# Recurrent stage: three TensorE jobs in other gaps, the plain base ahead of the transposed one, two copies on ScalarE

## What was changed

Of the front's jobs, the k norm (`ks`) stands three sections later, the stacking of v (`vst`) one section later. The group norm's squares product and the roots behind it leave section 0 and 1 of the tail, and stand in the back of the next turn, between the pairs and the first z. ScalarE and not VectorE copies the stacked values and the gate `gT` out of PSUM; the copies come after the four copies into `ari`. VectorE builds the plain base `inv` before the transposed one, with one wait more per half.

```diff
-                ("qs", "A"), ("ks", "A"), ("vst", "V"), ("g2", "V"), ("b", "V")]
+                ("qs", "A"), ("ks", "A"), ("vst", "A"), ("g2", "A"), ("b", "V")]
...
@@ TensorE, front
                 per_half("qs", const("ones16"), hsq["q"])
                 yield 11
+                yield 12
+                yield 13
                 pe.wait_ge(s_hsq.sem, s_hsq.at(t, 2))
                 per_half("ks", const("ones16"), hsq["k"])
-                for k in range(12, 16):
-                    yield k
+                yield 14
+                yield 15
+                yield 16
 
                 free("vst")
...
                 last.then_inc(s_job.sem, s_job.up())
-                yield 16
                 yield 17
                 project("g2", [w_up["g2"]], [tg[:, :]])
...
+            def group_squares(t):
+
+                pe.wait_ge(s_ysq.sem, s_ysq.at(t, 1))
+                for h in range(2):
+                    last = mm(ps[:, 7, COLS * h:COLS * h + COLS], ones64, ysq[:, h, :], start=True, stop=True)
+                last.then_inc(s_gvar.sem, s_gvar.up())
...
@@ TensorE, back, behind the pairs
                 give_way()
+                if t:
+                    group_squares(t - 1)
...
-                pe.wait_ge(s_vst.sem, s_vst.at(t, 0))
+                pe.wait_ge(took["A"].sem, took["A"].at(t, taken["vst"][1], back=1))
                 pe.wait_ge(s_invsb.sem, s_invsb.at(t, LEVELS - 1))
...
@@ ScalarE, front
                 last.then_inc(s_feat.sem, 1)
+                ready("vst")
+                f(v_st[:, :, :, :].rearrange("p a g d -> p (a g d)"), bank("vst"), ACT.Copy
+                  ).then_inc(took["A"].sem, took["A"].up())
+                ready("g2")
+                f(gT[:, :, :], halves(bank("g2")), ACT.Copy).then_inc(took["A"].sem, took["A"].up())
                 yield 18
...
+            def group_roots(t):
+
+                act.wait_ge(s_gvar.sem, s_gvar.at(t, 1))
+                f(ystd[:, :, :], halves(ps[:, 7, :]), ACT.Ln, bias=eps_gn, scale=1.0 / RD).then_inc(s_lngn.sem, s_lngn.up())
+                act.wait_ge(s_lngn.sem, s_lngn.at(t, 1))
+                f(ystd[:, :, :], ystd[:, :, :], ACT.Exp, scale=-0.5).then_inc(s_gstd.sem, s_gstd.up())
...
@@ VectorE, front, ahead of bonus
-                ready("vst")
-                ve.tensor_copy(v_st[:, :, :, :].rearrange("p a g d -> p (a g d)"), bank("vst")
-                               ).then_inc(took["V"].sem, took["V"].up())
-                dve.sem_inc(s_vst.sem, 1)
-
-                ready("g2")
-                ve.tensor_copy(gT[:, :, :], halves(bank("g2"))).then_inc(took["V"].sem, took["V"].up())
                 ready("b")
...
@@ VectorE, back, base
-                    ve.tensor_tensor(inv[:, p, :], am[:, p, 6, :], wide("low0", n=n), ALU.mult)
+                    ve.tensor_tensor(inv[:, p, :], am[:, p, 6, :], wide("low0", n=n), ALU.mult
+                                     ).then_inc(back_step.sem, back_step.up())
+                    dve.wait_ge(back_step.sem, back_step.at(t))
+                    ve.tensor_tensor(inv[:, p, :], inv[:, p, :], wide("eye64", n=n), ALU.add).then_inc(s_first.sem, s_first.up())
                     ve.tensor_tensor(invT[:, p, :], am[:, p, 0, :], wide("low0t", n=n), ALU.mult
                                      ).then_inc(back_step.sem, back_step.up())
                     dve.wait_ge(back_step.sem, back_step.at(t))
-                    ve.tensor_tensor(inv[:, p, :], inv[:, p, :], wide("eye64", n=n), ALU.add).then_inc(s_first.sem, s_first.up())
                     ve.tensor_tensor(invT[:, p, :], invT[:, p, :], wide("eye64", n=n), ALU.add
                                      ).then_inc(s_base.sem, s_base.up())
```

More of the change, by code:

```diff
@@ L217, in recurrent_phase @@
             "kk", "kk_squared", "log_decay", "decays", "r_times_k", "features"))
-        s_adec, s_vst = sig("a_r_decayed", 1), sig("v_stacked", 1)
+        s_adec = sig("a_r_decayed", 1)
         s_xsq, s_h, s_hsq, s_cut = sig("xn_squared", 1), sig("h", 1), sig("qk_squared", 2), sig("parts", 2)
@@ L227, in recurrent_phase @@
         s_store = sig("s_stored", 1, 32)
-        front_step, back_step, tail_step = sig("dve_front_step", 15), sig("dve_back_step", 5), sig("dve_tail_step", 2)
+        front_step, back_step, tail_step = sig("dve_front_step", 15), sig("dve_back_step", 7), sig("dve_tail_step", 2)
         s_base = sig("transposed_base", 2)
@@ L528, in tail @@
                 yield 0
[L529 to L532, removed]
+                if t == NT - 1:
+                    group_squares(t)
                 for k in range(1, 6):
@@ L643, in front @@
                 f(hsq["k"][:, :, :], hsq["k"][:, :, :], ACT.Exp, scale=-0.5).then_inc(s_rqk.sem, 1)
-                for k in range(12, 18):
+                for k in range(14, 18):
                     yield k
@@ L661, in back @@
                 give_way()
+                if t:
+                    group_roots(t - 1)
                 for lev in range(LEVELS - 1):
@@ L684, in tail @@
                 yield 0
[L685 to L688, removed]
+                if t == NT - 1:
+                    group_roots(t)
                 for k in range(1, 6):
```

## The program it belongs to

```python
r, k, v = xr @ W_r, xk @ W_k, xv @ W_v
a = sigmoid(a0 + xa @ a1 @ a2);  g = sigmoid(xg @ g1) @ g2
kk = normalised(k * k_k);        k = k * (1 + (a - 1) * k_a)
# per step and head (4 heads of 64), decay = exp(-exp(w))
S = S * decay + (S @ -kk) outer (kk * a) + v outer k
y = S @ r
y = (y - mean(y)) / sqrt(var(y) + EPS) * ln_w + ln_b
y = y + sum(r * k * r_k) * v
s = (y * g) @ W_o
```

## The kernel as it stood

| | |
|---|---|
| median of 3 runs | 2574.46 us (2572.38 to 2587.06) |
| profiled execution | 2576.95 us, span 2575.2 us |
| PE / DVE / ACT busy, share of the span | 93% / 74% / 50% |
| recurrent stage | up to about 1010 us |
| window 457.30 to 517.30 (about a turn) | PE 56.14 us, DVE 48.31, ACT 22.75; granted clock 0.97 |
| window 517.30 to 577.30 (the next) | PE 55.81 us, DVE 49.40, ACT 23.62; granted clock 1.00 |
| window 482.00 to 483.00 | granted clock 0.50 |

### One profiled run, no edit

How to read it: one execution, slowest core, us unless ns; L and a number is a source line. 1 busy time by engine, 2 the same in 40 slices (tenths; PEclk the granted TensorE clock), 3 DMA queues, 4 the chain that set the end, 5 groups by cost and what they waited for, 6 DMA issues and landing times. The chain is left out here.

```text
span 2575.2 us, 69340 instructions
## 1 busy us (share of the span) xinstructions
PE 2402.3 (93%) x28064; PEld 1739.9 (68%) x28064; DVE 1913.8 (74%) x3774; ACT 1276.1 (50%) x1940; POOL 189.4 (7%) x362
## 2 busy tenths in 40 slices
PE   5999999999999995899999999999999999999999
PEld 4777777777777775233333333333379999999999
DVE  6877778888788873788988988888656565665655
ACT  3334334333333330256667667666755454545454
POOL 0000000000000002121111011011350000000000
PEclk9999999999999997699999999999999999999999
DMA  2001000001101001122112112110210101010100
GB/s 80 15 23 31 23 23 23 23 23 27 27 25 25 23 18 34 30 79 58 34 35 67 27 41 54 32 51 10 86 64 21 41 21 40 23 39 24 37 25 24
DMA packets 144242, 90.24 MB, mean 35 GB/s; under 512 B 74688, under 2 KB 136768, under 8 KB 143872
## 3 DMA queue, kind: packets, MB, share of 16 engines
q1 hardware_dynamic: 141008, 79.92, 11.3%
q0 software_dynamic: 1840, 6.03, 0.7%
q10 hardware_dynamic: 1152, 0.79, 0.1%
HBM read 57.02 MB, written 29.36 MB: 34 GB/s over the span
## 5 line engine op out<-in xcount | busy, mean ns | idle before, releaser
L1406 DVE TENSOR_REDUCE a_mx<-ps 128x1 f32<-128x512 f32 (+3 forms) x1152 | 689.0, 655 | 110.1 <-PE ps L1239 57.0
L1382 ACT ACTIVATE a_pt<-ps 128x1024 f32<-128x1024 f32 (+3 forms) x640 | 540.4, 897 | 312.3 <-PE ps L1257 311.9
L1278 PE MATMUL ps<-a_pt,a_v_st 128*32 128x512 f32 (+3 forms) x2560 | 304.9, 549 | 1.1 <-POOL a_pt L1192 1.0
L1974 DVE TENSOR_TENSOR e_h_lo<-v_all,e_h_hi 128x512 fp32r<-128x512 f32 x208 | 151.5, 729 | 157.6 <-ACT e_h_hi L1824 154.7
L1257 PE MATMUL ps<-arena 64*128 64x512 bf16 (+7 forms) x1280 | 199.0, 355 | 18.7 <-ACT a_pt L1382 9.8
L1234 PE MATMUL ps<-arena 64*128 64x512 bf16 (+3 forms) x640 | 199.0, 370 | 16.7 <-DMA arena<-q_scratch 11.0
L1257 PE MATMUL ps<-a_qa,a_ka 64*128 64x512 bf16 (+7 forms) x1280 | 186.3, 349 | 15.3 <-ACT a_pt L1382 10.4
L1234 PE MATMUL ps<-a_ka,a_qa 64*128 64x512 bf16 (+3 forms) x640 | 186.1, 350 | 2.4 <-DVE a_mx L1406 1.1
L1822 ACT ACTIVATE v_all<-ps 128x512 f32<-128x512 f32 x176 | 104.4, 593 | 127.8 <-PE ps L1710 126.4
L1234 PEld LDWEIGHTS ps<-arena 64*128 64x128 bf16 x640 | 58.7, 96 | 160.8 <-DVE a_mx L1406 129.2
L1234 PEld LDWEIGHTS ps<-a_ka,a_qa 64*128 64x128 bf16 x640 | 57.6, 94 | 143.9 <-DVE a_mx L1406 124.3
(11 more groups left out here) (336 smaller groups left out, 5619.8 us busy)
## 6 DMA issues: line engine op xcount, KB each, us to landing
v_all<-o_scratch SPq DMA_DIRECT2D x256, 32.0 KB
o_scratch<-a_o_sb SPq DMA_DIRECT2D x31, 256.0 KB, 2.5
q_scratch<-r_q_part SPq DMA_DIRECT2D x192, 32.0 KB, 1.5
k_scratch<-r_k_part SPq DMA_DIRECT2D x192, 32.0 KB, 1.5
a_ka<-k_scratch SPq DMA_DIRECT2D x192, 32.0 KB, 1.8
a_qa<-q_scratch SPq DMA_DIRECT2D x192, 32.0 KB, 1.9
arena<-k_scratch SPq DMA_DIRECT2D x180, 32.0 KB, 1.9
arena<-q_scratch SPq DMA_DIRECT2D x180, 32.0 KB, 1.8
```

Of the source, the lines that this page charges most:

```text
L1278: last = mm(po[32 * h:32 * h + 32, off:512], v_st[b][:, j, h, :], pt[h // 2][g % 2][:, h % 2, off:512], start=(j == 0), stop=(j == 4 * qc ...
L1382: nc.scalar.activation(pt[x][g % 2][:, :, off:512], sc[x][:, :, off:512], ACT.Exp).then_inc(s_p[x], 1)
L1406: ve.tensor_reduce(mx[:, place_of(h0):place_of(h0) + heads, qt, kc], pm[:, k % RING, 0:heads * width].rearrange("p (h w) -> p h w", h=head ...
L1974: ve.tensor_tensor(lo[dst][:, o:o + 2, :], tmp[m % 2][:, :, :], hi[dst][:, o:o + 2, :], ALU.subtract).then_inc(s_lo.sem, s_lo.up())
```

## Expected

The prediction took TensorE to bound the recurrent stage's sixteen turns of about 60 us. Savings of 0.4 us in each of 14 full turns, about 6 us, and 1 us at the last turn gave 2567 us, range 2555 to 2578.

## On the chip

Run time went down by 0.83%.

The changed kernel took 2556.19 us (median of 6 runs, 2553.89 to 2561.96), the kernel before 2576.94 us beside it (6 runs, 2572.38 to 2587.36): a ratio of 0.9917, with a 95% interval of 0.9894 to 0.994. That is 20.8 us less, where the sum had made about 7. Most of the gain did not come for the reasons in the sum. The profiled execution took 2554.16 us.

The account below looks back on a forecast made before the run.

Parts of the forecast that it names:

- the sum: Forecast total: 0.4 us saved in each of 14 full turns, about 6 us, and 1 us at the last turn.
- Filling the waits for u: In TensorE's 0.56 us wait per chunk: stacking of v saves about 0.6 us per turn, k norm about even.
- Two copies taken from VectorE bring nothing: Ahead of the bonus: two copies of 0.6 us each fill time in which VectorE waits for TensorE anyway.
- The new order of the base costs 0.2 us: Signal about 0.3 us earlier, but VectorE's chain about 0.2 us longer, delaying the projection of g: net cost 0.2 us.
- Moving the group squares product only moves idle time: Between pairs and first z: VectorE works on without pause to the base, so idle time moves ahead of the last pair.
- As the idle time is split and not removed, I keep these: Falls to half clock in about every second turn, 1.1 us each, 8 us in all, were expected to remain.
- The last turn, forecast at 1 us: Last of the sixteen recurrent turns: the change was to save 1 us there.
- the case without falls: If the clock's falls to half in about every second turn went away, the time would be 2559 us.

## Afterwards

### Why the forecast time held and its main reason did not

The main cause of the 20.8 us is that TensorE's clock no longer falls to half in the full turns (turns 2 to 15 of sixteen, counted from gate product to gate product). The product of the group squares, moved between the pairs and the first z, does that; the filled waits for u are the smaller part. In the profiled executions 14 full turns had eight falls before and none after. A turn without a fall or a stall (an undisturbed turn) went from 58.97 to 58.73 us, 3.4 us in all. What the full turns lost beyond that went from 15.9 to 4.0 us: six falls behind the first z, at 1.2 us each, are 7.1 us of these 11.9; the rest goes with the places of the k norm and the stacking of v, and why stays open. The last turn gave 7.1 us and the first 1.3.

With the group squares product put back where it was, the falls came back in five turns, the undisturbed turn stayed at 58.73 us, and the kernel took 2568.4 us in place of 2556.2. With that product alone moved in the kernel before, the falls behind the z went from six to none and the kernel took 2570.6 us in place of 2577.1. With the k norm and the stacking of v put back it took 2567.4 us. Falls could be counted in one profiled execution of each kernel; the mean granted clock over a whole run, on record for every run, goes the same way, with a small overlap: 0.972 to 0.979 in the kernels with nothing in that wait, and 0.976 to 0.985 in those with something there.

The steps of the prediction:

- **Filling the waits for u (an intermediate of each chunk that ScalarE copies): right, a little large.** Forecast 0.6 us per turn for the stacking of v and nothing for the k norm, which was to open 0.7 us ahead of the chunks; 0.84 us opened. Put back, the two jobs cost 0.49 us per undisturbed turn, 6.9 us in all. The whole kernel lost 11.2 us by them; the other 4 us were not in the sum. 3.5 of them show as stalls and a fall in the full turns, which cost more with the jobs in the old gaps, for a reason that stays open.
- **Two copies taken from VectorE bring nothing: right.** With them back on VectorE an undisturbed turn took 58.72 us, against 58.73. The bonus behind them waits for a TensorE job in either case, for 1.36 us without the copies and 0.17 us with them.
- **The new order of the base costs 0.2 us: right.** Undone, an undisturbed turn took 58.47 us, 0.26 less.
- **Moving the group squares product only moves idle time: right for the waits.** Done alone in the kernel before, it brought the wait before the first z from 1.48 to 0.61 us, put one of 1.28 us before the last pair, and left the undisturbed turn at 58.97 us.
- **"As the idle time is split and not removed, I keep these": wrong, and this is the step that failed.** The prediction saw that the clock falls to half behind the waits around the first z in about every second turn. It priced these falls at 8 us and then kept them, because the idle time of the whole stretch would only be split. What the runs show is that the place of the idle time decides. Before, TensorE waited 1.48 us, ran one z of about 1.1 us and waited 0.74 us; behind that the clock fell in six of 14 turns. With 1.14 and 1.20 us around the z it fell in five. With 0.27 and 1.20 us, or 0.61 and 0.74 us, it never fell there, in five kernels of 14 turns each, though all five wait 1.3 to 1.4 us before the last pair too, with more work between that wait and the next. In the changed kernel's own first turn, which has no such product yet, the waits are 1.14 and 1.20 us, and the clock did fall. Four matmuls on constants in that wait had the same effect as the real product: no falls behind the z in 14 turns, an undisturbed one of the same 58.96 us, and 2568.7 us in place of 2577.1 (ratio 0.9975, 0.9947 to 1.0004, so its time alone would not prove it).
- **The last turn, forecast at 1 us: 7.1 us in the profiled executions.** TensorE waits 0.67 us before its first z in place of 2.07, but 0.77 us before the last pair are new; mostly it ran at full clock, and the other kernels suggest that this was chance. The windows there, kernel before, then changed kernel (us, PE, PEld, DVE, ACT and POOL busy, PEclk, DMA share, GB/s):

```profile
957.00:967.00 10.00, 6.02 (x108) 5.73 (x110) 3.60 (x8) 0.00 (x0) 0.00 (x0) 0.66 0.01 2
967.00:977.00 10.00, 8.10 (x154) 7.31 (x151) 4.65 (x7) 0.60 (x1) 0.00 (x0) 0.83 0.08 28
```

```profile
941.00:951.00 10.00, 5.90 (x171) 5.53 (x173) 5.16 (x10) 1.22 (x2) 0.00 (x0) 1.00 0.01 3
951.00:961.00 10.00, 7.04 (x164) 6.13 (x159) 5.65 (x11) 0.60 (x1) 0.00 (x0) 1.00 0.09 28
```

TensorE is idle for 4 of the first 10 us in both, at 0.66 of the clock in one and 1.00 in the other. The kernel that differs from the changed one only in the order of the base took 54.4 us for this part, and the one with only the two copies back 51.1 us; the changed one took 49.3 and the kernel before 56.4. Each was profiled once, and 49.3 us is the shortest last turn of all eight kernels. So the 7.1 us are probably not a property of the change alone, and such differences may be part of the spread of 8 us between runs of the changed kernel; no second profile shows it.

By what the undisturbed turns gained, 3.4 us, the time would have been 2573.5 us. The forecast of 2567 us was nearer, but its gain of about 7 us was only a third of the 20.8 us that came. Its range held with luck, by 1.2 us: the case without falls had been put at 2559 us and then set aside, and 2555 us still left room for it.

The Trainium skill, page "TensorE: Matmul & The Clock Gate", bears on this twice. Its section "HAM oscillation — how this bites in real kernels" gives long waits for data as what lets the clock drop; no single wait here is as long as those that it tells of. The longest before a fall behind the z in the full turns is 1.48 us, so by that rule alone these falls would not be expected, and the trace decides. The same page of the Trainium skill, section "A second HAM failure mode: psum-queue depth-cycling", says of another kernel that frequent short idle times between groups of matmuls made the clock swing as well. With that the traces here agree: 1.48 and 0.74 us around a z in the kernel before, and 0.50 granted behind them.

### What to carry to other kernels

When the profile shows TensorE's granted clock falling behind a pair of short waits, try to move independent work of TensorE into the first of them, even where another engine sets the time and the idle time only moves: here the move alone took away six falls of 1.2 us each in the full turns without shortening an undisturbed turn. Price such a move in two sums, one from undisturbed turns and one from the falls. And before an engine is relieved of work, look at what its next operation waits for: two copies of 0.6 us each came off VectorE in every turn, and it waited 1.36 us there instead.

### What was not expected of the hardware

- Waits of 1.1 to 1.5 us and 0.7 to 1.2 us with one z between them halved TensorE's clock in 11 of 28 full turns (two kernels), and not in the other 17, which have the same instructions. What decides between them was not found.
- Added matmuls that nobody reads made a kernel no slower (2568.7 against 2577.1 us).
- In the changed kernel TensorE kept the full clock through its whole last turn, though it was idle for 13.9 of 49.3 us; the kernel before, idle for 13.6 of 56.4 us, had about 20 us at half in that turn.
